# Turning the first half of y ahead of the first layer's two units

## The chip, the cores and the metric

The kernel runs on one core of one Trainium2 chip. The metric is the device time of one execution in microseconds, as the median of several runs. Engines are called PE (TensorE: matmuls and transposes), PEld (TensorE's weight loads), DVE (VectorE), ACT (ScalarE), POOL (GpSimd) and SP (SyncE, which issues the DMAs).

## What is computed

One block: linear attention, then a mixture of experts, each followed by a residual sum and a layer norm. The sequence has 2048 rows of 128 values.

```python
# attention: 16 heads, features f(x) = [1, x, x x^T] of 16 values, second order
A = jnp.tril(jnp.einsum('bhnf,bhmf->bhnm', qf, kf))
y = jnp.einsum('bhnm,bhme->bhne', A, v)
z = 1.0 / (jnp.einsum('bhlf,bhlf->bhl', qf, jnp.cumsum(kf, axis=2)) + EPS)
out = (y * z[..., None]).transpose(0, 2, 1, 3).reshape(b, l, 16 * 64) @ Wo
x = layernorm(x + out)
# experts: 12 of them, top 3 of each of three routings give C1, C2, C3
h = gelu(sum_e C1[:, e:e+1] * (x @ W1[e].T))
y = sum_e C2[:, e:e+1] * (h @ W2[e].T) + C3 @ b2
x = layernorm(x + y)
```

## The kernel before, in words

The 2048 rows are worked in 16 chunks of 128. Every engine has one hand-written queue, the same calls in the same order for each `chunk(k)`, k from 0 to 14, and a written-out end for the last chunk. There is no planner: the order of the text is the order of each engine, and semaphores (`wait_ge`) are all that ties the engines together. In chunk k PE finishes the attention of chunk k, prepares chunk n = k + 1, and does the experts of chunk c = k - 1. For k = 0 there is no expert work.

The stretch that the change touches lies in the first third of a chunk:

- `attend(k, d)` (matmuls of lines 351, 354 and 363) makes y for half d of the heads, in the two banks of `ef`.
- DVE's `normalize(k, d)` (lines 835 to 837) divides it into `yn` and counts up `yn_ready`.
- `turn_y(k, u)` (line 404) transposes half u of `yn`, four transposes of 128x128, into bank `A` of `abcd` for u = 0 and into `EB` of `ef` for u = 1. ACT's `take_turned_y(k, u)` (line 643) copies each into `yT`.
- `first(c, u)` (lines 306 to 308, three matmuls of 512 columns) is one of three units of the first expert layer. The units of four experts each go in the order 2, 0, 1. Unit 2 goes to bank `B`, unit 0 to bank `C`, unit 1 to `FB`.
- ACT's `first_products(c)` (line 675, four instructions) scales unit 2 by its routing weights; DVE's `first_mult(c, 0)` and `first_mult(c, 1)` (line 920) scale units 0 and 1.
- `query_rest(n)` (line 289, 32 small matmuls) writes all four banks of `abcd`, so everything that reads `A`, `B` and `C` has to be done first. Its waits are written in this order:

```python
pe.wait_ge(yt_ready, 2 * k + 1)          # yT half 0 is out of A        (line 484)
if k:
    pe.wait_ge(prod1_a, c + 1)           # ACT's products are out of B  (line 487)
    pe.wait_ge(prod1_v, 2 * c + 1)       # DVE's product is out of C    (line 488)
query_rest(n)                            # itself waits for qf_ready    (line 284)
```

In the built program one wait of such a set rides on the instruction itself, and the others stand ahead of it in PE's queue as instructions of their own (EVENT_SEMAPHORE), up to two semaphores in each.

Of the kernel before, what the change touches and what calls it, by code (L numbers as in the profile page):

```python
# [78 lines left out]
def block_kernel(nc, x, xT, wqk, wkv, wo, p_w, uT, w1T, w2T, b2, consts, sents, out):  # L79
    with ExitStack() as ctx:  # L80
# [112 lines left out]
        def first_count(c, u):  # L193

            return NU * c + ORDER.index(u) + 1
# [5 lines left out]
        def unit_chunk(U):  # L201

            return max(0, U - 5)

        with nc.Block() as block_:
# [23 lines left out]
            def _(pe):  # L229
# [5 lines left out]
                def project_unit(U, dst):  # L235

                    G, u = U // 4, U % 4
                    nc.tensor.matmul(dst[:], wqk_sb[:, u], xT_all[:, G * GRP:(G + 1) * GRP],  # L238
                                     start=True, stop=True).then_inc(unit_done, 1)
# [7 lines left out]
                def project_rest(u, dst):  # L247

                    if u == 0:
                        pe.wait_ge(in_xT, 16)  # L250
                    nc.tensor.matmul(dst[:, P:GRP], wqk_sb[:, u], xT_all[:, P:GRP], start=True, stop=True).then_inc(unit_done, 1)
# [116 lines left out]
                def grow_state(k, b, heads=range(HPB)):  # L368

                    if b == 0:  # L370
                        pe.wait_ge(kd_ready, k + 1)
                        pe.wait_ge(kc_ready, k + 1)
                    pe.wait_ge(kp_ready, 2 * k + b + 1)
                    for h in (HPB * b + i for i in heads):
                        c = (h - HPB * b) * DE
                        for half in HALVES:
                            mm = nc.tensor.matmul(s01[half, b, c:c + VW], kf[:, h, half], v1[:, h, :],  # L377
                                                  start=(k == 0 and h == HPB * b), stop=True, skip_group_check=True)
                    if heads[-1] == HPB - 1:
                        mm.then_inc(st_done, 1)  # L380
# [16 lines left out]
                def turn_y(k, u):  # L397

                    pe.wait_ge(yn_ready, 2 * k + u + 1)
                    if u == 0:  # L400
                        pe.wait_ge(qf_ready, 2 * min(k + 1, LAST) + 1)
                    y2 = yn[:].rearrange("p h e -> p (h e)")
                    for j in range(4):
                        mm = nc.tensor.transpose(TURN_Y_BANKS[k][u][:, j * P:(j + 1) * P], y2[:, (4 * u + j) * P:(4 * u + j + 1) * P], ident)
                    mm.then_inc(yt_done, 1)
# [12 lines left out]
                def turn_x1(k):  # L418

                    pe.wait_ge(x1_ready, k + 1)  # L420
                    pe.wait_ge(kd_ready, min(k + 2, LAST))
                    nc.tensor.transpose(A[:, 0:P], x1_all[:, k], ident).then_inc(x1t_done, 1)
# [36 lines left out]
                def chunk(k):  # L459

                    n, c = k + 1, k - LAG
                    if k:
                        turn_x1(c)
                    attend(k, 0)
                    if k == 0:
                        for u in range(4):
                            if u % 2 == 0:
                                pe.wait_ge(at_ready, u // 2 + 1)
                            project_rest(u, abcd[:, u])
                    query_features(n)  # L470
                    if k:
                        grow_state(k, 0, range(0, 3))
                    attend(k, 1)
                    if k == 0:
                        project_unit(4, bank[1])
                    if k:
                        pe.wait_ge(qf_ready, 2 * n + 2)
                        first(c, 2)
                        first(c, 0)
                    turn_y(k, 0)  # L480
                    turn_y(k, 1)
                    if k == 0:
                        pe.wait_ge(in_routers, 16 * 3)
                        nc.tensor.matmul(FB[:, 0:NR * NE], pw_sb[:], uT_sb[:], start=True, stop=True).then_inc(rw_done, 1)
                    pe.wait_ge(yt_ready, 2 * k + 1)
                    if k:
                        pe.wait_ge(prod1_a, c + 1)
                        pe.wait_ge(prod1_v, 2 * c + 1)
                    query_rest(n)
                    if k:  # L490
                        first(c, 1)
                    grow_state(k, 0, range(3 if k else 0, HPB))
                    scores(n)
                    project_y(k)
                    if k == 0:
                        pe.wait_ge(qk_ready, 6)
                    grow_state(k, 1)
                    if k:
                        pe.wait_ge(prod1_v, 2 * c + 2)
                        turn(c)  # L500
                    if n < LAST:
                        keys(n)
                    for U in range(4, 4 * NGRP):
                        if unit_chunk(U) == k and U != 4:
                            pe.wait_ge(at_ready, 2 * n + 1)
                            project_unit(U, B)
                    grow_delta(k)
                    values(n, 0)
                    if k:
                        bias2(c)  # L510
                    pe.wait_ge(qk_ready, min(k + 7, 4 * NGRP + 1))
                    values(n, 1)
                    if k:
                        pe.wait_ge(v_ready, 2 * n + 1)
                        second(c, 2)
                        pe.wait_ge(x1_ready, k + 1)
                        second(c, 1)
                        pe.wait_ge(dl_ready, k + 1)
                        second(c, 0)
# [13 lines left out]
                for k in range(LAST):  # L533
                    chunk(k)
# [44 lines left out]
            def _(act):  # L579
# [60 lines left out]
                def take_turned_y(k, u):  # L640

                    act.wait_ge(yt_done, 2 * k + u + 1)
                    nc.scalar.activation(yT[:, 4 * u:4 * u + 4, :], TURN_Y_BANKS[k][u][:].rearrange("p (j n) -> p j n", j=4),
                                         ACT.Copy).then_inc(yt_ready, 1)
# [22 lines left out]
                def first_products(c):  # L667

                    act.wait_ge(mix_ready, c + 1)
                    act.wait_ge(l1_done, first_count(c, 2))  # L670
                    if c:
                        act.wait_ge(hsum_ready, c)
                    src = FIRST_BANKS[c][2]
                    for j in range(EU):
                        last = nc.scalar.activation(prod1[:, EU + j // 2, :, j % 2], src[:, j * D:(j + 1) * D], ACT.Copy,  # L675
                                                    scale=mix_all[:, c, 0, 2 * EU + j:2 * EU + j + 1])
                    last.then_inc(prod1_a, 1)
# [50 lines left out]
                def chunk(k):  # L728

                    n, c = k + 1, k - LAG  # L730
                    if k:
                        take_turned_x1(c)
                        load_table(ACT.Exp)
                        routing_exp(c)
                    query_squares(n)
                    if k:
                        load_table(ACT.Gelu)
                    if k:
                        first_products(c)
                    if k == 0:  # L740
                        take_unit(4, bank[1])
                    take_turned_y(k, 0)
                    take_turned_y(k, 1)
                    rest_squares(n)
                    take_state(k, 0)
                    score_squares(n, 0)
                    if k:
                        gelu(c)
                    score_squares(n, 1)
                    if c >= 1:  # L750
                        output(c - 1)
                    if k:
                        take_hidden(c)
                    take_state(k, 1)
                    if n < LAST:
                        take_keys(n)
                    for U in range(4, 4 * NGRP):
                        if unit_chunk(U) == k and U != 4:
                            take_unit(U, B)
                    take_values(n, 0)  # L760
                    take_values(n, 1)
                    if k:
                        second_products(c)
                    if n < LAST:
                        key_constant(n)
# [17 lines left out]
                for k in range(LAST):  # L783
                    chunk(k)
# [454 lines left out]
```

## Time and profile before

| | |
|---|---|
| median of 3 runs | 395.59 us (394.98 to 397.26) |
| the profiled execution, its own time | 395.37 us |
| its span on the engines | 393.6 us |
| granted TensorE clock, mean | 0.996 |
| PE busy | 369.3 us, 94% of the span |
| PEld, DVE, ACT, POOL busy | 280.0, 267.8, 265.2, 142.3 us |
| one chunk in the middle (line 289 to line 289) | 23.1 us |

Times are microseconds from the start of the span. The busy share says which engine has the most work; what a change in one place is worth is read from the instructions there and from what each one waited for. PE's ends are modelled, so a small idle time in front of an instruction is better taken from the weight loads (PEld) and from the end of what released it.

### The profile page before, as it was taken

The numbers are of one execution on the slowest core, as the hardware profiler recorded it, in microseconds if no ns is written. First come the engines' busy times: TensorE is split into PE (matmuls) and PEld (weight loads), VectorE is DVE, ScalarE is ACT, GpSimd is POOL, SyncE is SP. The second block draws the span as 40 slices with busy tenths as digits, with TensorE's granted clock in tenths as the row PEclk, the third lists the DMA queues.
The fourth block names the chain that finished last, engine by engine and source line by source line (L and its number), as shares of the span: only waits on it lengthen the run. The fifth ranks groups of instructions, "written<-read, shape, count | busy, mean of one in ns | idle before, by whom it ended". The sixth has DMA issues, their size and how long they took to land.

```text
span 393.6 us, 13306 instructions
## 1 busy us (share of the span) xinstructions
PE 369.3 (94%) x5545; PEld 280.0 (71%) x5545; DVE 267.8 (68%) x664; ACT 265.2 (67%) x533; POOL 142.3 (36%) x245
## 2 busy tenths in 40 slices
PE   5988999999999999999999999999999999999882
PEld 2556777777777777778777777777777777777651
DVE  2435486767767675776767677676767868675785
ACT  2576657757777676777767776776867776776452
POOL 2199224161523416152251614226161422511122
PEclk9999999999999999999999999999999999999998
DMA  7800000000000000000000000000000000000000
GB/s 247 273 31 2 3 2 4 8 2 2 9 2 10 2 2 10 2 8 2 8 4 2 9 3 7 4 8 2 4 8 2 8 2 11 2 9 2 2 0 22
DMA packets 5267, 7.29 MB, mean 19 GB/s; under 512 B 652, under 2 KB 4056, under 8 KB 5208
## 3 DMA queue, kind: packets, MB, share of 16 engines
q1 hardware_dynamic: 5208, 6.44, 5.2%
q8 instruction: 45, 0.74, 0.8%
q14 instruction: 14, 0.11, 0.1%
HBM read 5.39 MB, written 1.05 MB: 16 GB/s over the span
## 4 chain that ended last, share of the span: by engine, by line
PE 77%; ACT 13%; DVE 5%; issue 3%; DMA 1%; SPq 0%; POOL 0%; POOLq 0%; DVEq 0%; ACTq 0%
PE ef L351 8%; PE s L377 8%; PE ef L414 7%; PE ef L354 7%; PE abcd L306 6%; PE abcd L278 5%; PE abcd L300 4%; PE abcd L308 4%; ACT L664 4%; PE abcd L307 4%; ACT prod L675 4%; PE ef L363 3%; PE abcd L238 2%; PE ef L306 2%; PE abcd L393 2%
## 5 line engine op out<-in xcount | busy, mean ns | idle before, releaser
L1106 POOL TENSOR_TENSOR kf<-k 128x1088 f32<-128x1088 f32 x30 | 66.6, 2241 | 12.5 <-ACT k L717 12.5
L351 PE MATMUL ef<-st,qf 128*64 128x66 f32 x960 | 59.9, 224 | 2.1 <-issue 0.2
L354 PE MATMUL ef<-v,at 128*64 128x66 f32 x1024 | 61.1, 222 | 0.1
L351 PEld LDWEIGHTS ef<-st,qf 128*64 128x64 f32 x960 | 50.2, 137 | 7.7 <-issue 6.9
L354 PEld LDWEIGHTS ef<-v,at 128*64 128x64 f32 x1024 | 52.2, 137 | 1.3 <-issue 1.3
L613 ACT ACTIVATE qf<-abcd,cst 128x1024 f32<-128x1024 f32 x32 | 33.9, 1111 | 27.2 <-PE abcd L278 27.2
L844 DVE SCALAR_TENSOR_TENSOR at<-abcd,cst 128x1024 f32<-128x1024 f32 x32 | 38.8, 1224 | 13.2 <-ACT abcd L626 13.2
L664 ACT ACT_TABLE_LOAD x32 | 41.1, 1283 | 1.3 <-PEq L1233 0.7
L626 ACT ACTIVATE abcd<-abcd,cst 128x1024 f32<-128x1024 f32 x32 | 34.6, 1083 | 9.5 <-PE abcd L300 9.5
L1111 POOL TENSOR_TENSOR ve<-mv,cst 128x1 f32<-128x1 f32 x16 | 3.0, 189 | 104.6 <-DVE mv L882 104.6
L377 PEld LDWEIGHTS s<-v,kf 128*64 128x64 f32 x840 | 28.1, 137 | 17.8 <-issue 16.0
L920 DVE TENSOR_TENSOR prod<-ef,mix_all 128x512 f32<-128x512 f32 x28 | 19.4, 692 | 31.0 <-PE ef L308 31.0
L631 ACT ACTIVATE v<-abcd 128x512 f32<-128x512 f32 x30 | 18.0, 600 | 25.1 <-PE abcd L308 25.0
L377 PE MATMUL s<-v,kf 128*64 128x66 f32 x840 | 34.3, 227 | 0.0
L414 PEld LDWEIGHTS ef<-wo_sb,yT 128*128 128x128 f32 x256 | 29.8, 191 | 5.0 <-issue 5.0
L414 PE MATMUL ef<-wo_sb,yT 128*128 128x128 f32 x256 | 32.8, 281 | 0.0
L966 DVE TENSOR_REDUCE x_all<-prod 128x128 f32<-128x1792 f32 (+1 forms) x18 | 32.5, 1804 | 0.0
L938 DVE TENSOR_REDUCE hsum<-prod 128x128 f32<-128x1536 f32 x16 | 28.1, 1753 | 1.1 <-ACT prod L675 0.5
L920 DVE TENSOR_TENSOR prod<-abcd,mix_all 128x512 f32<-128x512 f32 x33 | 22.7, 691 | 8.1 <-PE abcd L308 8.1
L637 ACT ACTIVATE st<-s 128x455 f32<-128x455 f32 x30 | 16.1, 538 | 10.8 <-PE s L377 10.8
L837 DVE TENSOR_TENSOR yn<-ef,rden 128x512 f32<-128x512 f32 x32 | 22.1, 691 | 1.1
L675 ACT ACTIVATE prod<-abcd,mix_all 128x128 f32<-128x128 f32 x60 | 17.3, 379 | 6.5 <-issue 3.8
(179 smaller groups left out, 814.1 us busy)
## 6 DMA issues: line engine op xcount, KB each, us to landing
out<-x_all SPq DMA_DIRECT2D x16, 64.0 KB, 1.5
xT_all<-xT SPq DMA_DIRECT2D x1, 960.0 KB, 8.6
w_raw<-w1T SPq DMA_DIRECT2D x1, 768.0 KB, 4.5
w_raw<-w2T SPq DMA_DIRECT2D x1, 768.0 KB, 9.4
w_raw<-wkv SPq DMA_DIRECT2D x1, 640.0 KB, 6.6
wo_sb<-wo SPq DMA_DIRECT2D x1, 512.0 KB, 9.6
wqk_sb<-wqk SPq DMA_DIRECT2D x1, 256.0 KB, 2.5
cst<-consts SPq DMA_DIRECT2D x1, 213.0 KB, 4.0
```

The costliest lines, as they stand in the source:

```text
L351: nc.tensor.matmul(ef[half, p, c:c + VW], qf[k % 2][:, h, half], st[:, h, :], start=first, stop=False, skip_group_check=True)
L354: mm = nc.tensor.matmul(ef[half, p, c:c + VW], at[:, h, half], v1[:, h, :], start=first and not k, stop=True, skip_group_check=True)
L377: mm = nc.tensor.matmul(s01[half, b, c:c + VW], kf[:, h, half], v1[:, h, :], start=(k == 0 and h == HPB * b), stop=True, skip_group_check= ...
L414: mm = nc.tensor.matmul(EB[:, 0:D], yT[:, j, :], wo_sb[:, j, :], start=(j == 0), stop=(j == NH * DV // P - 1))
L613: nc.scalar.activation(qf[n % 2][:, 8 * p:8 * p + 8, :], abcd[:, 2 * p:2 * p + 2, :].rearrange("p g (j n) -> p (g j) n", j=4), ACT.Square, ...
L626: nc.scalar.activation(pair, pair, ACT.Square, bias=one_col, scale=0.25).then_inc(sq_ready, 1)
L664: nc.scalar.activation(table_out[:, loads[0]:loads[0] + 1], table_probe[:], function)
L675: last = nc.scalar.activation(prod1[:, EU + j // 2, :, j % 2], src[:, j * D:(j + 1) * D], ACT.Copy, scale=mix_all[:, c, 0, 2 * EU + j:2 * ...
L844: nc.vector.scalar_tensor_tensor(out=at[:, heads, :], in0=abcd[:, 2 * p:2 * p + 2, :].rearrange("p g (j n) -> p (g j) n", j=4), scalar=1.0 ...
L920: return nc.vector.tensor_tensor(prod[:, 2 * u:2 * u + 2].rearrange("p a d b -> p a b d"), src[:].rearrange("p (a b d) -> p a b d", a=2, b=2),
L966: last = nc.vector.reduce_sum(x1_all[:, c, cols], prod2[:, :, cols].rearrange("p a d b -> p d a b"), AX_XY)
L1106: nc.gpsimd.tensor_tensor(out4, here, ahead, ALU.mult).then_inc(kp_ready, 1)
```

## The change

Two calls move, one on each of two engines. On PE `turn_y(k, 0)` goes from behind `first(c, 2)` and `first(c, 0)` to ahead of them and of their wait. On ACT `take_turned_y(k, 0)` goes from behind `first_products(c)` to ahead of it. Nothing is added or removed, the banks stay the same, and the last chunk's written-out end is not touched. For k = 0 the order stays as it was.

```diff
                     attend(k, 1)
                     if k == 0:
                         project_unit(4, bank[1])
+                    turn_y(k, 0)
                     if k:
                         pe.wait_ge(qf_ready, 2 * n + 2)
                         first(c, 2)
                         first(c, 0)
-                    turn_y(k, 0)
                     turn_y(k, 1)
...
                     query_squares(n)
                     if k:
                         load_table(ACT.Gelu)
-                    if k:
-                        first_products(c)
                     if k == 0:
                         take_unit(4, bank[1])
                     take_turned_y(k, 0)
+                    if k:
+                        first_products(c)
                     take_turned_y(k, 1)
                     rest_squares(n)
```

## Rows read from the trace of the kernel before

**Rows 1.** The page: busy time of PE, its share of the span, instructions.

```profile
PE 369.3 (94%) x5545; PEld 280.0 (71%) x5545; DVE 267.8 (68%) x664; ACT 265.2 (67%) x533; POOL 142.3 (36%) x245
```

**Rows 2.** Waits of PE over the whole span: us in total, times, longest.

```profile
PE abcd L289 <- ACT yT L643: 4.2, 15, 0.6
```

**Rows 3.** Timeline of PE around line 289 of chunk 8: start, length.

```profile
206.85 0.72 PE L363 MATMUL ef<-sx,qx 64*128 64x130 f32 x8
207.50 0.50 PE L306 MATMUL abcd<-w_hi,x1T_hi 128*128 128x512 f32 x1
...
208.07 0.39 PE L308 MATMUL abcd<-w_hi,x1T_lo 128*128 128x512 f32 x1
...
208.77 0.39 PE L308 MATMUL abcd<-w_hi,x1T_lo 128*128 128x512 f32 x1
209.00 0.60 PE L404 MATMUL abcd<-cst,yn 128*128 128x128 f32 x4
209.43 0.60 PE L404 MATMUL ef<-cst,yn 128*128 128x128 f32 x4
210.28 0.51 PE L289 MATMUL abcd<-qk,cst 32*32 32x128 f32 x32 [0.25 <-ACT yT L643]
210.72 0.50 PE L306 MATMUL ef<-w_hi,x1T_hi 128*128 128x512 f32 x1
```

**Rows 4.** Timeline of the weight loads in the same stretch.

```profile
207.50 0.19 PEld L306 LDWEIGHTS abcd<-w_hi,x1T_hi 128*128 128x128 f32 x1
207.61 0.19 PEld L307 LDWEIGHTS abcd<-w_lo,x1T_hi 128*128 128x128 f32 x1
...
208.77 0.58 PEld L404 LDWEIGHTS abcd<-cst,yn 128*128 128x128 f32 x4
```

**Rows 5.** Timeline of ACT in the same stretch.

```profile
204.62 2.12 ACT L613 ACTIVATE qf<-abcd,cst 128x1024 f32<-128x1024 f32 x2 [1.68 <-PE abcd L278]
...
208.06 0.20 ACT L664 ACTIVATE table_out<-table_probe 128x1 f32<-128x1 f32 x1
208.55 1.15 ACT L675 ACTIVATE prod<-abcd,mix_all 128x128 f32<-128x128 f32 x4 [0.29 <-issue]
209.63 0.60 ACT L643 ACTIVATE yT<-abcd 128x512 f32<-128x512 f32 x1
210.12 0.59 ACT L643 ACTIVATE yT<-ef 128x512 f32<-128x512 f32 x1
```

**Rows 6.** Timeline of DVE in the same stretch.

```profile
203.97 0.69 DVE L837 TENSOR_TENSOR yn<-ef,rden 128x512 f32<-128x512 f32 x1
...
208.06 0.69 DVE L837 TENSOR_TENSOR yn<-ef,rden 128x512 f32<-128x512 f32 x1
...
209.27 0.69 DVE L920 TENSOR_TENSOR prod<-abcd,mix_all 128x512 f32<-128x512 f32 x1 [0.52 <-PE abcd L308]
```

**Rows 7.** Line 488: waits in PE's own queue, ns, first and last start.

```profile
L488 PEldq EVENT_SEMAPHORE  x14: 51/51/51, 47.9 to 346.4; - x14
```

**Rows 8.** Line 284, the same view, from 209 to 211 us.

```profile
L284 PEldq EVENT_SEMAPHORE  x1: 51/51/51, 210.1 to 210.1; - x1
```

**Rows 9.** Timeline of chunk 0, 21.2 to 22.2 us.

```profile
21.32 0.42 DVE L862 TENSOR_TENSOR kf<-kdiag,s 128x256 f32<-128x256 f32 x1
...
21.97 0.34 PEld L278 LDWEIGHTS abcd<-qk,cst 32*128 32x128 f32 x8 [1.64 <-issue]
```

**Rows 10.** Line 266: waits in PE's own queue.

```profile
L266 PEldq EVENT_SEMAPHORE  x1: 51/51/51, 21.8 to 21.8; - x1
```

**Rows 11.** Line 267: waits in PE's own queue.

```profile
L267 PEldq EVENT_SEMAPHORE  x1: 51/51/51, 21.9 to 21.9; - x1
```

**Rows 12.** Six stretches of 2 us behind line 289: length, PE busy (instructions), others.

```profile
210.28:212.28 2.00, 2.00 (x55) 1.32 (x55) 0.58 (x2) 1.12 (x2) 1.02 (x3) 1.00 0.03 8
...
220.28:222.28 2.00, 2.00 (x9) 1.66 (x10) 1.47 (x5) 1.21 (x4) 2.00 (x2) 1.00 0.04 12
```

**Rows 13.** Timeline of chunk 1, 47.1 to 48.8 us.

```profile
47.16 0.69 DVE L920 TENSOR_TENSOR prod<-abcd,mix_all 128x512 f32<-128x512 f32 x1 [0.53 <-PE abcd L308]
...
48.20 0.51 PE L289 MATMUL abcd<-qk,cst 32*32 32x128 f32 x32 [0.28 <-ACT yT L643]
```

**Rows 14.** Timeline of chunk 14, 345.6 to 347.3 us.

```profile
345.70 0.69 DVE L920 TENSOR_TENSOR prod<-abcd,mix_all 128x512 f32<-128x512 f32 x1 [0.52 <-PE abcd L308]
...
346.71 0.51 PE L289 MATMUL abcd<-qk,cst 32*32 32x128 f32 x32 [0.25 <-ACT yT L643]
```

## The prediction

> **What bounds the kernel now.** I read the page first for the bound, then PE's list of waits, then the timelines of the stretch that is edited, engine by engine, and last the waits that stand in PE's own queue. PE is busy 94% of the span [rows 1], and in the loop its waits have one name: line 289, `query_rest`, 4.2 us over 15 times [rows 2]. Everywhere else PE goes from one group to the next, so a chunk lasts as long as PE's queue, plus what line 289 waits. The question is therefore narrow: does line 289 start earlier or later?
>
> In chunk 8, PE starts the last attention matmuls at 206.85, unit 2 at 207.50, ends it at 208.46 (208.07 + 0.39), ends unit 0 at 209.16 (208.77 + 0.39), then turns both halves of y from 209.00 and 209.43, and starts line 289 only at 210.28 [rows 3]. Three things have to be over by then:
>
> - ACT's copy of yT half 0, which ends at 209.63 + 0.60 = 210.23 [rows 5]. It lies behind the four products (208.55 to 209.70), which themselves wait for unit 2.
> - ACT's products, over at 209.70 [rows 5].
> - DVE's product of unit 0, over at 209.27 + 0.69 = 209.96 [rows 6].
>
> The copy is last, and line 289 starts 0.05 us behind its end. This is the wait that the edit goes at.
>
> A smaller thing in the same place decides the sum. The waits of `query_rest` are not taken all at once. The wait of line 488 (DVE's product) is an instruction of PE's queue, 14 times in the kernel, from 47.9 to 346.4 [rows 7]; in chunk 8 a second one, marked line 284, follows it at 210.1 [rows 8]; the wait for the copy has no such row and rides on line 289's first weight load. So DVE's product must be over, then PE steps through a further queue wait, and only then looks at line 289 itself.
>
> What such steps cost is to be seen once in the kernel, in chunk 0. There the late event is DVE's line 862, which ends at 21.32 + 0.42 = 21.74; the load of line 278 starts at 21.97, 0.23 us behind it [rows 9]. Two queue waits lie between, of lines 266 and 267, at 21.8 and 21.9 [rows 10, 11]: the same build as at line 289. Where the last event is the one on the instruction itself, it is 0.05 us. From DVE's product on, line 289 could therefore start at 209.96 + 0.23 = 210.19 now. It starts at 210.28: DVE's way has only 0.09 us to spare.
>
> The Trainium skill (Perfetto Trace Analysis, Identifying Dependency Chains) says that an instruction with waits on several engines may have EventSemaphore instructions put ahead of it; the two rows of that kind ahead of line 289 agree [rows 7, 8].
>
> **The change part by part.** No instruction is added or removed, no DMA is touched, and no wait is added to the program. What moves is behind what each call stands.
>
> *PE, `turn_y(k, 0)` ahead of the units.* Its two waits are long met: half 0 of `yn` is written at 203.97 + 0.69 = 204.66 [rows 6], and `abcd`'s bank `A` is read out by the squares that end at 204.62 + 2.12 = 206.74 [rows 5]. So the four transposes start where unit 2 starts now, at 207.50. They cost what they cost now: from 209.00 to 209.43, 0.43 us [rows 3]. Their sum on PE is unchanged, but the two units lie behind them: unit 2 ends at 208.46 + 0.43 = 208.89 and unit 0 at 209.16 + 0.43 = 209.59. `turn_y(k, 1)` starts at 209.43 as before.
>
> Is 0.43 right? A first weight load behind the attention is not hidden (load at 207.50, the next at 207.61), while one behind a unit is (the transposes' loads start at 208.77, their first matmul at 209.00) [rows 3, 4]. That 0.11 us passes from unit 2 to the transposes; if unit 2's load is then hidden behind the transposes, the shift stays 0.43. I take this, because the transposes' load behind a unit, one full-array kind behind another, is hidden. If unit 2's is not, the shift is 0.54. If the transposes' load is hidden even behind the attention, where unit 2's is not now, it is 0.43 - 0.11 = 0.32; no row shows that.
>
> The Trainium skill (TensorE: Matmul & The Clock Gate, The mechanism) says in one sentence that a weight load overlaps matmuls in flight only where the row groups differ, in another that one for the background buffer may be pulled ahead too. By the first, unit 2's load would stand bare behind the transposes, a shift of 0.54, and the time would be the 401.7 of the third rival below; the load of the transposes at 208.77 under unit 0's matmul speaks for the second.
>
> *ACT, copy ahead of the products.* The transposes end at about 207.50 + 0.11 + 0.60 = 208.21, and ACT is busy with its table function to 208.06 + 0.20 = 208.26 [rows 5]. The copy runs 208.27 to 208.87. Back-to-back copies start 0.49 apart (209.63, 210.12 [rows 5]), so ACT can take the products from 208.76; they wait for unit 2, 208.89 + 0.09 = 208.98, and end at 208.98 + 1.15 = 210.13. The second copy follows at 210.06, before 210.12 now. The copy has left the path, as the edit says; the products end 0.43 later than now, still ahead of DVE.
>
> *DVE, not edited.* `first_mult(c, 0)` waits for unit 0 and for nothing else (DVE ends `yn` at 208.75 [rows 6]). It moves with unit 0: 209.70 to 210.39. It is now the last of the three.
>
> *Line 289.* It starts at 210.39 + 0.23 = 210.62 in place of 210.28: **0.34 us later**. Put otherwise, the shift of 0.43 less the 0.09 to spare. ACT's 210.13 lies well ahead of this.
>
> *Does the delay stay?* Behind line 289 all is released by PE or by what PE released: unit 1, the scores, `project_y`, the state, the second layer. In the six stretches of 2 us from 210.28 to 222.28 PE is busy 2.00 of 2.00 in each [rows 12], and its list has no other wait that returns in each chunk. There is no slack to take it up, and DVE and ACT behind it move along. So the chunk gets 0.34 longer.
>
> *The count.* k = 0 has no units, the last chunk's text is unchanged; 14 chunks have the new order. First and last look like the middle: DVE's product ends at 47.85 and line 289 starts at 48.20; 346.39 and 346.71 [rows 13, 14]; 210.28 - 209.96 = 0.32 in chunk 8.
>
> Sum: 14 x 0.34 = 4.8 us. The profiled execution took 395.37 us (span 393.6), 0.22 under the median of 395.59. 395.37 + 4.8 = **400.1 us**, 1.2% over it. A measurement of this kernel tells a change from none at about 0.5%, 2.0 us, or 0.14 us a chunk.
>
> **Bounds of the unknown.** The step through the queue: 0.05 (nothing but the usual release) to 0.23. With 0.05 line 289 starts at 210.44, 0.16 later, and the sum is 2.2 us. I take 0.23, since the two queue waits stand there in the trace and the one place with the same build shows it. The shift: 0.32 to 0.54, that is 0.23 to 0.45 a chunk, 3.2 to 6.3 us.
>
> **Rivals.**
>
> 1. *The steps in the queue cost nothing.* 395.37 + 14 x 0.16 = 397.6 us. For it: they are 0.05 us long as records. Against: chunk 0's 0.23. Chance 0.08. It lies at the edge of what can be told.
> 2. *Faster or the same: the copy goes off the path and DVE doesn't take its place.* This is so if unit 0 ends later by less than the 0.09 that DVE has to spare; from there on line 289 could start as early as 210.19, and the gain would be at most 14 x 0.09 = 1.3 us: 394.1. It would need four transposes of 0.43 to be hidden but for 0.09, where the one bare load ahead of them is 0.11 us. Chance 0.03.
> 3. *The unit's first load is bare behind the transposes*: 0.11 more, 14 x 0.45 = 6.3, 401.7 us. Against it the loads in [rows 4]. Chance 0.07.
> 4. *The delay is taken up later in the chunk*, by a wait behind line 289 on something that does not move: 395.4 us. For it: nothing but the gaps that modelled ends can hide; against it [rows 12] and [rows 2]. Chance 0.06.
>
> **How the numbers follow.** The forecast has 0.76 and a range of its own from 399.0 to 401.0 (0.26 to 0.40 a chunk). The 80% range reaches down to rival 1 and up to rival 3, 397.6 to 401.7, and leaves out rivals 2 and 4 and a part of the edges. Faster by over 0.5% needs 0.14 us a chunk, more than the wait that can be taken away: 0.02. Within 0.5%: rivals 2 and 4 and half of rival 1, 0.12. Slower: the rest, 0.86.
>
> **What would show it.** Right: line 289 waits for DVE's line 920 and no longer for ACT's line 643; the first copy stands ahead of the products, at about 0.8 us behind the start of PE's transposes; from the last attention group's start to line 289 it is 3.77 us (now 3.43); the queue wait of `prod1_v` comes 0.4 later and 0.2 us lie between DVE's end and the load of line 289; a chunk takes 23.5 us. Wrong: line 289 starts 0.05 behind DVE's product (rival 1), or 3.88 behind the attention group (rival 3); the chunk stays at 23.1 though line 289 is later (rival 4); or the waits are folded in another way in the new build, so that DVE's product rides on line 289 itself.

## The result, and the profile after

The change makes the kernel slower: 401.01 us as the median of seven runs (399.2 to 401.99) against 395.59 us (394.63 to 397.55), a ratio of 1.0128 with a 95% interval of 1.0102 to 1.0154, that is 4.0 to 6.1 us. The span of the profiled execution grew from 393.6 to 398.1 us, by 4.5. Its own time, 401.01, lies 2.9 us over its span, where it was 1.8 before; seven executions of the changed kernel had spans of 397.4 to 399.1 us. So I read the effect from the span and above all from the chunks, where most repeat to a hundredth, and not from one execution's time. A span is not exact either: over its timed executions the kernel before had spans from 391.9 to 395.7 us.

First the waits of PE, over the whole span, that answer to [rows 2]:

```profile
PE abcd L289 <- DVE prod L920: 6.2, 10, 0.6
PE abcd L245 <- DMA xT_all<-xT: 3.8, 1, 3.8
PE abcd L289 <- ACT yT L643: 3.3, 5, 0.7
```

Line 289 now waits 9.5 us in 15 times, where it was 4.2, and mostly for DVE's product. One of the 15 is chunk 0, where nothing changed. The other four that name ACT's copy are to be read with care: the copy was over 1.8 to 1.9 us before line 289's load in all of them. In two of the four line 289 stands as in the ten, 0.23 us behind DVE's product; in the other two, at 48.44 and 212.79, it comes 0.08 to 0.09 us later still. What delays it there is not known; such single chunks, some 0.1 us longer, stand in the traces of other kernels of this document as well, the one before among them.

The stretch itself, in chunk 9: PE, then the weight loads, ACT and DVE. They answer to [rows 3] to [rows 6], and the first row is line 289 of the chunk ahead.

```profile
212.79 0.51 PE L289 MATMUL abcd<-qk,cst 32*32 32x128 f32 x32 [0.71 <-ACT yT L643]
```

```profile
232.50 0.72 PE L363 MATMUL ef<-sx,qx 64*128 64x130 f32 x8
233.15 0.66 PE L404 MATMUL abcd<-cst,yn 128*128 128x128 f32 x4
...
234.10 0.40 PE L308 MATMUL abcd<-w_hi,x1T_lo 128*128 128x512 f32 x1
...
234.80 0.39 PE L308 MATMUL abcd<-w_hi,x1T_lo 128*128 128x512 f32 x1
235.03 0.60 PE L404 MATMUL ef<-cst,yn 128*128 128x128 f32 x4
236.25 0.51 PE L289 MATMUL abcd<-qk,cst 32*32 32x128 f32 x32 [0.62 <-DVE prod L920]
```

```profile
233.14 0.42 PEld L404 LDWEIGHTS abcd<-cst,yn 128*128 128x128 f32 x4
233.53 0.19 PEld L306 LDWEIGHTS abcd<-w_hi,x1T_hi 128*128 128x128 f32 x1
...
236.22 0.27 PEld L289 LDWEIGHTS abcd<-qk,cst 32*32 32x32 f32 x32 [0.83 <-issue]
```

```profile
233.70 0.20 ACT L664 ACTIVATE table_out<-table_probe 128x1 f32<-128x1 f32 x1
233.84 0.60 ACT L643 ACTIVATE yT<-abcd 128x512 f32<-128x512 f32 x1
234.59 1.15 ACT L675 ACTIVATE prod<-abcd,mix_all 128x128 f32<-128x128 f32 x4
235.66 0.60 ACT L643 ACTIVATE yT<-ef 128x512 f32<-128x512 f32 x1
```

```profile
235.30 0.69 DVE L920 TENSOR_TENSOR prod<-abcd,mix_all 128x512 f32<-128x512 f32 x1 [0.91 <-PE abcd L308]
```

The copy is over at 234.44 and the products at 235.74; DVE's product is last, at 235.99, and line 289's first weight load starts 0.23 us behind it. From the attention group's start to line 289 it is 236.25 - 232.50 = 3.75 us; before it was 210.28 - 206.85 = 3.43 [rows 3]. Line 289 to line 289 is 236.25 - 212.79 = 23.46, before 23.14. 14 x 0.32 = 4.5 us is what the span grew by. Counted from chunk 0's line 289 (27.13 before, 26.96 now) to the end it is 4.65: two of the chunks have the further 0.09, and what lies ahead of that line, where nothing was edited, took 0.17 less.

What stands in PE's queue has not changed. Lines 488 and 284 of chunk 9, answering to [rows 8]:

```profile
L488 PEldq EVENT_SEMAPHORE  x1: 51/51/51, 236.0 to 236.0; - x1
```

```profile
L284 PEldq EVENT_SEMAPHORE  x1: 51/51/51, 236.1 to 236.1; - x1
```

And behind line 289 PE is busy all the time, as it was in [rows 12]; here the first and the last of six stretches of 2 us:

```profile
236.25:238.25 2.00, 2.00 (x55) 1.32 (x55) 0.64 (x2) 0.70 (x2) 1.03 (x3) 1.00 0.00 0
...
246.25:248.25 2.00, 2.00 (x9) 1.65 (x10) 1.47 (x5) 1.21 (x4) 2.00 (x2) 1.00 0.00 0
```

### The profile page after: what moved, and what is told of

It is laid out like the page before. It is cut to its first block, busy times and chain, and to the rows that moved or that the text cites. A ratio compares the mean times of both kernels' runs of the same rounds, so it can differ in the third digit from the quotient of the medians.

```text
span 398.1 us, 13306 instructions
## 1 busy us (share of the span) xinstructions
PE 368.4 (93%) x5545; PEld 279.6 (70%) x5545; DVE 267.9 (67%) x664; ACT 266.1 (67%) x533; POOL 142.7 (36%) x245
## 4 chain that ended last, share of the span: by engine, by line
PE 85%; DVE 7%; ACT 4%; issue 2%; DMA 1%; SPq 0%; POOL 0%; POOLq 0%; DVEq 0%; ACTq 0%
PE ef L351 8%; PE s L377 8%; PE abcd L306 7%; PE ef L354 7%; PE ef L414 7%; PE abcd L308 6%; PE abcd L307 5%; PE ef L363 5%; PE abcd L278 5%; PE abcd L300 4%; PE abcd L238 2%; PE ef L306 2%; DVE prod L920 2%; PE abcd L393 2%; PE abcd L404 2%
## 5 line engine op out<-in xcount | busy, mean ns | idle before, releaser
L363 PE MATMUL ef<-sx,qx 64*128 64x130 f32 x240 | 21.5, 297 | 0.0
```

Of the source, the lines that this page charges most:

```text
L363: mm = nc.tensor.matmul(ef[:, p, c:c + 2 * DE], qx[HALVES[p], g, :], sx[HALVES[p], g].rearrange("p a b -> p (a b)"), start=False, stop=Tru ...
```

## Experiments

Spans are of the profiled execution; the kernel before has 393.6 us, the changed one 398.1. Ratios are to the kernel before, from timed runs on the same chip. As spans of one kernel differ by up to some 2 us to either side, the time from one line 289 to the next is given beside them where the argument needs it.

**Each engine's half alone.** `pe_only` is the first hunk of the change, `act_only` the second.

```diff
 # pe_only, PE's queue                        # act_only, ACT's queue
+turn_y(k, 0)                                 +take_turned_y(k, 0)
 first(c, 2)                                   first_products(c)
 first(c, 0)                                  -take_turned_y(k, 0)
-turn_y(k, 0)
```

> Only PE's half of the change; ACT still scales unit 2 before it copies half 0 of y. Theory (line 289 waits for the later of two ways, each with its price): unit 2 ends 0.39 us later as in the changed kernel, the products run 208.94 to 210.09 on the clock of chunk 8, the copy ends at 210.62, line 289 starts at 210.67, so 0.39 us a chunk over the kernel before, 5.5 us in all, about 1 us more than the full change, and line 289 waits for ACT's line 643 again. Rival (DVE's product alone decides, ACT's order is without effect): 4.5 us over before, as the full change.

> Only ACT's half: the copy stands ahead of the products, PE turns y behind the units as before. Theory: the copy waits for the transposes (209.60) and holds up the products to 210.11 to 211.26; with one queue step line 289 starts at 211.37, 1.1 us a chunk later, 15 us in all. Rival (ACT has slack, the products are not on the way): no more than 2 us over before.

Measured: `pe_only` 399.0 us of span (+5.4), ratio 1.0121 (1.0074 to 1.0168); `act_only` 408.9 us (+15.3), ratio 1.0362 (1.0291 to 1.0432). PE's waits in either kernel:

```profile
PE abcd L289 <- ACT yT L643: 9.8, 15, 0.8
```

```profile
PE abcd L289 <- ACT prod L675: 18.7, 14, 1.3
```

Both spans lie within 0.3 us of the theory, but with `pe_only` in part by luck. The copy is last again there, as expected, yet a chunk takes 23.48 us, 0.34 more than before and not 0.39; the 14 chunks and the end are 5.0 us longer, and the other 0.4 lie ahead of chunk 0's line 289, where nothing was edited. Against the full change (23.46 a chunk) ACT's half takes back 0.02 us a chunk, 0.3 in all. So the shift of the units is the harm.

Why 0.34: the attention group and the copy in `act_only`, then in `pe_only`.

```profile
214.39 0.72 PE L363 MATMUL ef<-sx,qx 64*128 64x130 f32 x8
217.17 0.60 ACT L643 ACTIVATE yT<-abcd 128x512 f32<-128x512 f32 x1 [1.38 <-PE abcd L404]
217.66 1.14 ACT L675 ACTIVATE prod<-abcd,mix_all 128x128 f32<-128x128 f32 x4
```

```profile
233.28 0.72 PE L363 MATMUL ef<-sx,qx 64*128 64x130 f32 x8
235.37 1.15 ACT L675 ACTIVATE prod<-abcd,mix_all 128x128 f32<-128x128 f32 x4 [0.69 <-issue]
236.38 0.61 ACT L643 ACTIVATE yT<-abcd 128x512 f32<-128x512 f32 x1
```

In `act_only` no product stands ahead of the copy, and still it starts 2.78 us behind the attention group, just where it starts in the kernel before (209.63 - 206.85). So what held the copy before were PE's transposes, and ACT's products were only the next in line. With the transposes early (`pe_only`) the products hold it: it starts 0.14 us before their end, where it was 0.07 before, and comes 0.32 later instead of 0.39.

ACT's half alone is far worse, 1.09 us a chunk: in one queue the copy waits for transposes that come late, and the products, whose unit 2 was long ready, wait behind it. The two moves belong together; the loss comes from PE's.

**Which of the waits rides on line 289.** One edit, made in the changed kernel and in the one before. No work moves.

```diff
+                    if k:
+                        pe.wait_ge(prod1_v, 2 * c + 1)
                     pe.wait_ge(yt_ready, 2 * k + 1)
                     if k:
                         pe.wait_ge(prod1_a, c + 1)
-                        pe.wait_ge(prod1_v, 2 * c + 1)
                     query_rest(n)
```

> The changed kernel with one thing changed: the wait for DVE's product is written first of the four ahead of line 289, so that it rides on the instruction and the others stand in PE's queue. Theory (0.2 of the delay are steps in PE's queue behind the late event): line 289 starts 0.05 us behind DVE's line 920 in place of 0.26, 0.2 us a chunk less, 2.9 us below the changed kernel and about 1.7 us over the one before. Rival (the steps cost nothing, the 0.26 us are DVE's release): the changed kernel's span, 398.1 us, within 0.5 us.

> The kernel before with the same one thing changed: now the wait for ACT's copy, the late one there, stands in PE's queue and DVE's rides on line 289. No work moves. Theory: line 289 starts 0.13 to 0.21 us behind where it was, 1.8 to 2.9 us in all. Rival (the order in which waits are written is free): span 393.6 us as before, within 0.5 us.

Measured: `after_v_first` 395.2 us of span, 2.9 under the changed kernel, ratio 1.0051 (1.0028 to 1.0073). DVE and the weight loads there:

```profile
233.67 0.69 DVE L921 TENSOR_TENSOR prod<-abcd,mix_all 128x512 f32<-128x512 f32 x1 [0.91 <-PE abcd L308]
...
234.42 0.24 PEld L289 LDWEIGHTS abcd<-qk,cst 32*32 32x32 f32 x32 [0.66 <-DVE prod L921]
```

DVE's product ends at 234.36 and the load starts 0.06 us behind it, where it is 0.23 in the changed kernel. With that the changed order costs 1.6 us of span and not 4.5 (23.26 us a chunk, 0.12 over before). So 0.2 us of each chunk's delay is nothing but the place of one wait: no engine works longer or later.

`before_v_first`: 394.6 us of span (+1.0), ratio 1.0038 (1.0012 to 1.0063). Here the size was missed: 1.0 and not 1.8 to 2.9. The rows show why:

```profile
L284 PEldq EVENT_SEMAPHORE  x15: 51/418/420, 25.7 to 347.3; - x15
```

```profile
210.08 0.60 ACT L644 ACTIVATE yT<-abcd 128x512 f32<-128x512 f32 x1
...
210.75 0.25 PEld L289 LDWEIGHTS abcd<-qk,cst 32*32 32x32 f32 x29 [0.50 <-DVE prod L921]
```

The late wait now sits in the second of the two queue waits, line 284, which stands there for 0.42 us, and has only line 289 behind it; the load follows the copy's end (210.68) by 0.07 us. From the attention group to line 289 it is 3.47 us (207.31 to 210.78), 0.04 more than before, 0.6 us in all. Of the other 0.4 us of the span 0.2 lie ahead of chunk 0's line 289 (27.32 for 27.13), and the rest in single chunks that are some 0.1 us longer. So the price is by place: 0.05 or 0.06 us on the instruction, 0.07 in the last queue wait, 0.23 in the first of two. `act_only` has the late wait in line 284 too: it stands there for 1.20 us, and the load (218.87) follows the end of ACT's products (218.80) by 0.07.

**Only the transposes between unit 2 and unit 0.** PE's order is first(c, 2), turn_y(k, 0), first(c, 0), turn_y(k, 1); ACT's is that of before.

```diff
                         first(c, 2)
+                    turn_y(k, 0)
+                    if k:
                         first(c, 0)
-                    turn_y(k, 0)
                     turn_y(k, 1)
```

> The kernel before with PE's turn_y(k, 0) put between unit 2 and unit 0; ACT's order as before (products, then copy). Theory (what counts is that DVE's unit 0 lies behind the transposes): the copy is over at 210.23 as before, unit 0 ends 0.43 us later, line 289 starts 0.33 a chunk later, 4.6 us in all, and waits for DVE, as in the changed kernel. Rival (the loss comes from unit 2 and the products behind the transposes, or from ACT's new order): no change, 393.6 us of span.

Measured: 399.5 us of span (+5.9), ratio 1.014 (1.0102 to 1.0177). Chunk 10, PE first, then ACT and DVE:

```profile
256.03 0.72 PE L363 MATMUL ef<-sx,qx 64*128 64x130 f32 x8
...
258.38 0.39 PE L308 MATMUL abcd<-w_hi,x1T_lo 128*128 128x512 f32 x1
258.61 0.60 PE L404 MATMUL ef<-cst,yn 128*128 128x128 f32 x4
259.83 0.51 PE L289 MATMUL abcd<-qk,cst 32*32 32x128 f32 x32 [0.62 <-DVE prod L921]
```

```profile
258.75 0.61 ACT L644 ACTIVATE yT<-abcd 128x512 f32<-128x512 f32 x1
258.88 0.69 DVE L921 TENSOR_TENSOR prod<-abcd,mix_all 128x512 f32<-128x512 f32 x1 [0.96 <-PE abcd L308]
```

Unit 0 ends 2.74 us behind the attention group's start (258.77 - 256.03), against 2.31 before: the shift is 0.43 here, since no bare load is saved. The copy is over at 259.36, DVE at 259.57, and line 289 comes at 3.80 us, 0.37 later than before, 5.2 us in 14 chunks. The rival (no change) is out: ACT's order is that of before, its copy is even over 0.05 us sooner (3.33 us behind the attention group, before 3.38), as it no longer waits for the transposes, and unit 0 behind the transposes is enough for the loss. From chunk 0's line 289 to chunk 14's it is 325.1 us, before 319.6: 5.5 more, for four of the chunks are some 0.1 us longer still. Ahead of that it is 0.7 us less, and behind it 1.1 more, at a lower mean granted clock (before, then this one, from 0.15 us behind line 289 on):

```profile
346.70:393.60 46.90, 36.28 (x398) 26.42 (x398) 31.75 (x77) 23.44 (x57) 8.60 (x26) 0.96 0.03 7
```

```profile
351.70:399.50 47.80, 37.71 (x398) 27.45 (x386) 31.91 (x77) 23.05 (x56) 8.66 (x26) 0.93 0.03 7
```

**The wait filled with other work.** If all that is lost is PE standing still, work that needs none of the three banks must get it back.

```diff
 # unit1_ahead; after_unit1_ahead is the same edit in the changed kernel
+                    if k:
+                        first(c, 1)
                     pe.wait_ge(yt_ready, 2 * k + 1)
...
                     query_rest(n)
-                    if k:
-                        first(c, 1)

 # state_ahead; after_state_ahead is the same edit in the changed kernel
+                    if k:
+                        grow_state(k, 0, range(3, 6))
                     pe.wait_ge(yt_ready, 2 * k + 1)
...
-                    grow_state(k, 0, range(3 if k else 0, HPB))
+                    grow_state(k, 0, range(6 if k else 0, HPB))

 # unit1_state1: unit1_ahead and this
+                    if k:
+                        grow_state(k, 1, range(0, 2))
                     scores(n)
...
-                    grow_state(k, 1)
+                    grow_state(k, 1, range(2 if k else 0, HPB))
```

> The kernel before with first(c, 1), unit 1, ahead of the waits of line 289: its bank FB needs none of them. Theory (line 289's wait of 0.4 us is PE time that other work can fill, and the next link is ACT's squares of line 620): line 289 starts at 210.57 on the clock of chunk 8, the scores at 212.0 in place of 212.24, 0.24 a chunk, 3.4 us less than before. Rival (no gain, since what is taken out of this wait comes back as a wait of the scores for line 620): 0 to 0.5 us.

> The kernel before with three of the four heads of the second piece of grow_state(k, 0) (heads 3 to 5, 12 matmuls, about 0.47 us) ahead of the waits of line 289. Theory: they fill the wait nearly to the end, line 289 starts at 210.36, the scores 0.35 us a chunk earlier, 4.9 us less than before. Rival: as above, the wait comes back at the scores, no gain.

> The changed kernel with the same three heads of grow_state ahead of the waits of line 289. Theory: line 289 still starts where DVE's way lets it (0.32 later than before), but the wait is filled; 0.46 a chunk less than the changed kernel, 6.4 us, that is about 1.9 us under the kernel before. Rival (the delay of line 289 itself is what costs, filled or not): the changed kernel's 398.1 us.

> unit1_ahead with two heads of grow_state(k, 1) (8 matmuls, 0.3 us) moved ahead of the scores, where unit1_ahead left a wait of 0.3 us for line 620. Theory (each wait of PE that other work fills is gained in full, until DVE's masks become the last link in the chunks without a projection): 0.3 us in ten chunks, 3 us under unit1_ahead's 391.2, 388.2 of span, and a wait of line 388 for DVE in the last four. Rival (the scores are now delayed, DVE's chain behind them is the bound): 391 us.

> The changed kernel with unit 1 ahead of the waits of line 289. Theory (the change costs only because PE has nothing to do until DVE's product is out): PE reaches line 289 about 0.66 us behind the turned half 1, DVE's way ends within 0.05 us of that, so the span is 391.2 to 392 us and the change no longer costs anything that can be told, against 4.5 us by itself. Rival (the change's later unit 0 delays the rest of the chunk by another way): 394 us or more.

| kernel | span, us | ratio to before |
|---|---|---|
| unit1_ahead | 391.2 | 0.993 (0.9907 to 0.9953) |
| after_unit1_ahead | 390.9 | 0.993 (0.9913 to 0.9946) |
| state_ahead | 392.9 | 0.9961 (0.9944 to 0.9978) |
| after_state_ahead | 394.2 | 0.9999 (0.9982 to 1.0015) |
| unit1_state1 | 388.7 | 0.9882 (0.9862 to 0.9902) |

With unit 1 ahead the change's 4.5 us are gone; a chunk takes 22.94 us in the changed order and 22.99 in the old one. That is the sharpest test of the cause, for in `after_unit1_ahead` everything else of the change is still there. The gain over before is 0.15 us a chunk and not 0.24, 2.4 us of span and not 3.4, because the next link shows, the scores (line 300) waiting for ACT's squares, here in `unit1_ahead` from 50 to 345 us:

```profile
PE abcd L300 <- ACT qx L620: 4.0, 13, 0.3
```

`unit1_state1` fills that one too and is the fastest, 1.2% under the kernel before. PE's only wait from 50 to 345 us is then DVE's mask, in three chunks; the fourth that the theory had is in chunk 14, behind that window, 0.6 us long (0.3 in the kernel before):

```profile
PE abcd L388 <- DVE at L846: 0.7, 3, 0.2
```

`state_ahead` was expected 4.9 us under before and came out at 0.7 of span, 1.5 by the ratio. Line 289 has no wait in its loop chunks, and yet ten of them gain 0.17 us each (22.97 for 23.14), half of the 0.35 expected, and the last three nothing (22.37 to 22.50 us for 22.34). In those three PE's list names line 388 waiting for DVE's masks; here over the whole span, where the longest of the four is chunk 14's:

```profile
PE abcd L388 <- DVE at L846: 1.2, 4, 0.6
```

The ten are another matter. Line 377 (`grow_state`) and the scores behind it (line 300), before and in `state_ahead`:

```profile
234.75 0.69 PE L377 MATMUL s<-v,kf 128*64 128x66 f32 x16
235.37 1.15 PE L300 MATMUL abcd<-qk 32*128 32x256 f32 x16
```

```profile
231.36 0.57 PE L377 MATMUL s<-v,kf 128*64 128x66 f32 x12
231.87 0.50 PE L289 MATMUL abcd<-qk,cst 32*32 32x128 f32 x32
...
233.20 0.34 PE L377 MATMUL s<-v,kf 128*64 128x66 f32 x4
233.47 1.15 PE L300 MATMUL abcd<-qk 32*128 32x256 f32 x16
```

The 16 matmuls take 0.62 us in one run of them, and 0.51 and 0.27 when they are split, 0.16 more. That is nearly all that is missing from 0.35. No further run tests it. The 0.7 is also less than the chunks gained because the stretch behind the last line 289 takes 47.8 us, before 46.9, at a mean granted clock of 0.93, as in `turn_between`. `after_state_ahead` came to 394.2, 3.9 under the changed kernel, where 6.4 were expected: 0.35 us a chunk and not 0.46, missed in the same way. Its rival, that the delay of line 289 costs whether filled or not, is out.

## Why the prediction was right

**What bounds line 289.** Right. It had two ways within 0.09 us of each other, the copy and DVE's product. The change takes the copy off and puts unit 0, and so DVE's product, behind four transposes. The waits name line 920 in ten chunks where they named line 643, and `turn_between` brings the loss with ACT's order untouched.

**The shift.** The prediction had 0.43 and bounds of 0.32 and 0.54; it is 0.39: the transposes take from 233.14 to 233.53, load to load, and unit 0 ends 2.69 us behind the attention group's start (235.19 - 232.50), against 2.31 in [rows 3]. In the bare place behind the attention, the four transposes start a little faster than between two units: 0.39 in place of 0.43. `turn_between`, where they stand between units, has the full 0.43. Unit 2's load behind the transposes is hidden, for a bare one would have made the shift some 0.5, so rival 3 is out. The same 0.04 to 0.05 us show in `turn_y(k, 1)`: it starts 2.53 us behind the attention group (235.03 - 232.50), not at 2.58 "as before".

**The steps in PE's queue.** Right at 0.23 for the late wait in the first of two, from one place in chunk 0 [rows 9 to 11]; rival 1 (0.05) is out by `after_v_first`. The Trainium skill (Perfetto Trace Analysis, Identifying Dependency Chains) says that such EventSemaphore instructions may stand ahead of an instruction; the trace agrees (lines 488 and 284, at 236.0 and 236.1), and the runs put prices on them.

**The copy and the products.** The copy stands ahead and is over before the products, as forecast, and is no longer a cause. One reading was not right: the prediction has the copy of before "behind the four products", but `act_only` shows that PE's transposes held it, with the products next, some 0.06 us behind. The sum does not need this, since in the changed kernel both come early enough. `act_only` met the same reckoning at 1.09 us a chunk for 1.1; `pe_only`, where it matters, missed by about this.

**The term not seen.** Line 289's first matmul starts 0.03 us behind its load in the changed kernel (236.22, 236.25), and together with it before (both at 210.28). So 0.39 - 0.09 + 0.03 makes 0.32 or 0.33; 0.34 was forecast. Two small errors of opposite sign nearly cancel; that 0.34 came out so close is luck.

**Does the delay stay?** Right: 23.46 us a chunk in place of 23.14, in the three last ones 22.67 in place of 22.34. Rival 4 is out. Rival 2 (the same or faster) fails at its own condition, a shift under 0.09.

**The sum.** 4.8 us was forecast, the span grew 4.5, and the medians are 5.4 apart, with an interval of 4.0 to 6.1. The part of the execution's time that lies beside the span, 1.8 us in one profiled execution and 2.9 in the other, was taken as fixed; it is not. This, and not the mechanism, puts the median 0.9 us over the 400.1 and at the upper edge of the narrower range (401.0).

## What to carry to other kernels

Where several waits stand ahead of an instruction, find the last two and how far apart they are: an edit that takes the last one off gains no more than this distance, here 0.09 us, and loses as soon as it delays the other by more. Write the wait that is met last first of its set: in these builds the first one rides on the instruction. In the changed kernel this was worth 0.2 us each time and nothing had to move. And before reordering producers, look for work that needs none of what is waited for: moving unit 1 into the gap gave 2.4 us, and took away the loss of the changed order. Move a whole group if you can: the one that was split lost 0.16 us of what it should have gained.

## What the runs showed of the hardware

- A late wait costs by its place in PE's queue: 0.05 to 0.06 us to the weight load where it is on the instruction, 0.07 in the last EVENT_SEMAPHORE ahead of it, 0.23 in the first of two (in most chunks; a few have some 0.1 us more).
- Four transposes of 128x128 take 0.43 us between full-array matmuls and 0.39 where they come first behind the 64-row matmuls of the attention.
- Sixteen matmuls of line 377 (128x66 each) take 0.62 us in one run, and 0.51 and 0.27 us when 12 and 4 of them stand apart.
- The device time of an execution lay 1.8 us over its span in one profile and 2.9 in another.
